# Graph network on eight cores: the first query and key weights issued by ScalarE, and new places for all jobs

## What was changed

The transfer of W_qk pair 0 is taken from SyncE's list and is issued by ScalarE, as the first instruction of its program. All tables of places are new: BEFORE, FIRST, SECOND, LAST and the places of the unit steps and of the weighs. The instructions themselves and their number stay the same; what differs is their order on each engine. In BEFORE the key product now comes before the query product, and the conversion of W_qk pair 1 before the mask rows and both splits. The diff is cut to the tables of BEFORE, the head of those of FIRST, a part of LAST, and the code:

```diff
 BEFORE_JOBS = [
-    (15.954, "mask_rows", 0, 2.232), (22.55, "query", 0, 4.819), (23.564, "key", 0, 7.978)]
+    (10.204, "mask_rows", 0, 4.047), (13.834, "key", 0, 0.984), (21.415, "query", 0, 7.668)]
 
 BEFORE_SIDE = [
-    (1.75, "x_split", 0), (7.551, "x_split", 1), (10.262, "mask_cast", 0), (17.882, "weights", 0),
-    (29.665, "weights", 1)]
+    (1.508, "x_split", 0), (4.275, "x_split", 1), (9.085, "mask_cast", 0), (9.64, "weights", 0),
+    (12.3, "weights", 1)]
 
 FIRST_JOBS = [
-    (0.578, "key", 1, 2.118), (2.592, "query", 1, 0.114), (4.258, "query", 2, 1.662), (4.51, "value", 0, 3.394),
-    (5.955, "att_product", 0, 2.125), (7.561, "value", 1, 1.518), (9.687, "key", 2, 1.295),
...
+    (0.066, "query", 1, 0.576), (1.984, "key", 1, 0.675), (4.511, "query", 2, 0.887), (5.137, "value", 0, 1.471),
+    (6.089, "value", 1, 2.077), (6.602, "value", 2, 1.902), (8.745, "value", 3, 3.555),
...
 FIRST_SIDE = [
-    (0.392, "weights", 2), (0.648, "edge_exp", 0), (1.338, "edge_sum", 0), (1.641, "pair_masks", 0),
-    (1.923, "edge_mask", 0), (2.158, "weights", 3), (2.505, "weights", 4), (5.319, "edge_sum", 1),
-    (5.725, "edge_exp", 1), (6.683, "hop_constants", 0), (7.22, "edge_mask", 1), (7.244, "edge_exp", 2),
...
+    (0.238, "edge_sum", 0), (0.395, "edge_exp", 0), (0.457, "weights", 2), (0.582, "weights", 3),
+    (1.015, "pair_masks", 0), (2.086, "hop_constants", 0), (2.188, "weights", 4), (5.83, "edge_sum", 1),
+    (6.206, "edge_exp", 1), (6.267, "edge_mask", 0), (7.328, "edge_exp", 2), (7.332, "edge_mask", 1),
...
 LAST_SIDE = [
...
-    (13.677, "edge_score", 0), (13.727, "alpha_exp", 0), (14.051, "late_moments1", 0), (14.204, "edge_score", 1),
-    (14.309, "edge_score", 2), (14.356, "alpha_exp", 1), (14.513, "late_normalize1", 0), (14.843, "edge_score", 3),
-    (15.208, "alpha_mult", 1), (16.583, "alpha_split", 0), (16.713, "alpha_mult", 2), (17.745, "alpha_exp", 2),
-    (18.084, "alpha_low", 0), (18.219, "alpha_low", 1), (18.58, "alpha_split", 1), (18.733, "alpha_low", 2),
...
+    (12.441, "late_hop1_split", 1), (14.964, "late_moments1", 0), (15.122, "alpha_mult", 1),
+    (15.588, "edge_score", 0), (15.673, "edge_score", 1), (15.993, "edge_score", 2), (16.104, "alpha_exp", 0),
+    (16.464, "alpha_exp", 1), (16.8, "edge_score", 3), (17.155, "alpha_mult", 2), (17.98, "late_moments1", 1),
+    (18.097, "alpha_exp", 2), (18.344, "alpha_low", 0), (18.669, "alpha_low", 1), (18.958, "alpha_split", 0),
...
@@ -621,8 +622,9 @@
             sp.sem_inc(out_stored.sem, 16)
             load_x_turned(0)
             for i in range(HT):
-                sp.dma_start(raw_weights[i], w_qk[i].rearrange("p (t n) -> p t n", t=KT)).then_inc(qkv_loaded[i], 16)
-                if i == 0:
+                if i > 0:
+                    sp.dma_start(raw_weights[i], w_qk[i].rearrange("p (t n) -> p t n", t=KT)).then_inc(qkv_loaded[i], 16)
+                else:
                     sp.dma_start(mask_row_u8[:, :], nodemask.rearrange("(a b) n -> a (b n)", a=1)).then_inc(mask_loaded, 16)
             load_adj(0)
             sp.dma_start(raw_v, w_v.rearrange("p (t n) -> p t n", t=KT)).then_inc(qkv_loaded[HT], 16)
@@ -944,6 +946,7 @@
 
         @block.scalar
         def _(act):
+            act.dma_start(raw_weights[0], w_qk[0].rearrange("p (t n) -> p t n", t=KT)).then_inc(qkv_loaded[0], 16)
 
             def weights_high(i):
```

More of the change, by code:

```diff
@@ L44 @@
-    (5.955, "att_product", 0, 2.125), (7.561, "value", 1, 1.518), (9.687, "key", 2, 1.295),
-    (10.031, "value", 2, 2.214), (11.139, "value", 3, 1.919), (16.314, "query", 3, 1.902), (19.15, "key", 3, 2.365),
-    (25.209, "key", 0, 2.313), (25.537, "query", 0, 3.745)]
+    (0.066, "query", 1, 0.576), (1.984, "key", 1, 0.675), (4.511, "query", 2, 0.887), (5.137, "value", 0, 1.471),
+    (6.089, "value", 1, 2.077), (6.602, "value", 2, 1.902), (8.745, "value", 3, 3.555),
+    (9.333, "att_product", 0, 2.332), (11.632, "key", 2, 4.379), (18.056, "query", 3, 1.694),
@@ L48 @@
+    (19.332, "key", 3, 3.936), (25.566, "key", 0, 2.679), (27.852, "query", 0, 2.334)]
 FIRST_SIDE = [
-    (0.392, "weights", 2), (0.648, "edge_exp", 0), (1.338, "edge_sum", 0), (1.641, "pair_masks", 0),
-    (1.923, "edge_mask", 0), (2.158, "weights", 3), (2.505, "weights", 4), (5.319, "edge_sum", 1),
-    (5.725, "edge_exp", 1), (6.683, "hop_constants", 0), (7.22, "edge_mask", 1), (7.244, "edge_exp", 2),
-    (7.834, "edge_exp", 3), (8.943, "edge_sum", 2), (9.833, "edge_mask", 2), (10.57, "setup_hop12", 0),
@@ L53 @@
[L53 to L57, removed]
@@ L59 @@
-SECOND_JOBS = [
[L60 to L65, removed]
@@ L67 @@
-SECOND_SIDE = [
[L68 to L79, removed]
@@ L81 @@
-LAST_JOBS = [
-    (0.155, "late_hop12", 0, 3.739), (0.268, "late_hop12", 1, 4.215), (0.635, "late_hop12", 2, 4.111),
-    (2.249, "late_hop12", 3, 3.12), (3.39, "out_product", 0, 2.901), (3.447, "out_product", 1, 3.768),
[9 rows of a table removed]
-LAST_SIDE = [
-    (3.59, "head_split", 2), (5.777, "head_half", 0), (6.261, "head_half", 1), (6.663, "stats0", 0),
-    (6.83, "moments0", 0), (8.299, "normalize0", 0), (8.484, "stats0", 1), (8.845, "moments0", 1),
-    (9.557, "alpha_mult", 0), (9.653, "normalize0", 1), (9.861, "late_hop1_split", 0), (9.885, "late_hop1_split", 1),
-    (13.677, "edge_score", 0), (13.727, "alpha_exp", 0), (14.051, "late_moments1", 0), (14.204, "edge_score", 1),
-    (14.309, "edge_score", 2), (14.356, "alpha_exp", 1), (14.513, "late_normalize1", 0), (14.843, "edge_score", 3),
-    (15.208, "alpha_mult", 1), (16.583, "alpha_split", 0), (16.713, "alpha_mult", 2), (17.745, "alpha_exp", 2),
-    (18.084, "alpha_low", 0), (18.219, "alpha_low", 1), (18.58, "alpha_split", 1), (18.733, "alpha_low", 2),
-    (19.386, "alpha_exp", 3), (19.719, "alpha_split", 2), (19.774, "alpha_mult", 3), (20.053, "alpha_low", 3),
[7 rows of a table removed]
@@ L111 @@
-UNITS_FIRST = [
[L112 to L117, removed]
@@ L119 @@
-UNITS_SECOND = [
-    (0.202, "score", 0), (0.24, "score", 2), (1.528, "max", 0), (1.531, "max", 1), (3.009, "exp", 0),
-    (3.062, "exp", 1), (3.187, "inverse", 0), (3.211, "max", 2), (3.282, "inverse", 1), (3.338, "max", 3),
-    (3.821, "scale", 0), (3.988, "scale", 1), (4.072, "exp", 2), (4.649, "turn", 0), (4.806, "turn", 1),
-    (4.871, "exp", 3), (5.017, "inverse", 2), (5.222, "inverse", 3), (6.036, "scale", 2), (6.36, "scale", 3),
-    (6.725, "take", 0), (7.138, "turn", 2), (7.174, "take", 1), (7.184, "turn", 3), (8.635, "take", 2),
-    (8.735, "take", 3)]
+    (0.238, "edge_sum", 0), (0.395, "edge_exp", 0), (0.457, "weights", 2), (0.582, "weights", 3),
@@ new lines @@
+    (1.015, "pair_masks", 0), (2.086, "hop_constants", 0), (2.188, "weights", 4), (5.83, "edge_sum", 1),
+    (6.206, "edge_exp", 1), (6.267, "edge_mask", 0), (7.328, "edge_exp", 2), (7.332, "edge_mask", 1),
+    (10.007, "edge_sum", 2), (10.059, "edge_exp", 3), (10.373, "edge_mask", 2), (10.527, "edge_sum", 3),
+    (10.616, "setup_out", 0), (12.043, "edge_mask", 3), (13.521, "keep_value", 0), (14.18, "setup_out", 1),
+    (14.409, "pair_masks", 4), (15.702, "setup_out", 2), (18.39, "setup_hop0", 0), (19.405, "add_bias", 0),
@@ new lines @@
+    (20.132, "head_split", 0), (21.699, "x_split", 0), (22.46, "add_bias", 1), (23.374, "x_split", 1),
+    (25.768, "add_bias", 2), (26.574, "setup_out", 3), (27.088, "setup_hop0", 1), (27.271, "head_split", 1),
+    (28.333, "add_bias", 3), (30.942, "setup_hop12", 0), (31.717, "setup_hop12", 1)]
+SECOND_JOBS = [
+    (0.382, "value", 0, 1.299), (2.26, "query", 1, 2.124), (4.121, "value", 1, 0.523), (5.702, "key", 1, 2.238),
+    (5.993, "out_product", 0, 2.173), (8.816, "value", 2, 1.506), (10.606, "value", 3, 3.287),
+    (12.035, "out_product", 1, 0.37), (13.329, "x1_transpose", 0, 1.326), (14.01, "query", 2, 1.543),
+    (14.403, "key", 2, 2.136), (16.571, "x1_transpose", 1, 1.034), (17.831, "hop0", 0, 1.783),
+    (18.786, "hop0", 1, 0.911), (19.502, "query", 3, 0.917), (19.996, "hop0", 2, 0.313), (20.302, "hop0", 3, 0.126),
+    (21.082, "source_score", 0, 1.344), (23.989, "key", 3, 0.548)]
@@ new lines @@
+SECOND_SIDE = [
+    (0.203, "head_split", 2), (0.698, "edge_exp", 0), (2.021, "edge_mask", 0), (2.113, "edge_exp", 1),
+    (2.19, "edge_sum", 0), (5.319, "edge_exp", 2), (5.418, "edge_mask", 1), (5.482, "edge_sum", 1),
+    (6.331, "head_split", 3), (6.502, "edge_mask", 2), (8.478, "edge_sum", 2), (8.711, "stats0", 0),
+    (9.43, "edge_exp", 3), (9.863, "moments0", 0), (11.403, "edge_mask", 3), (11.553, "normalize0", 0),
+    (11.613, "edge_sum", 3), (12.685, "stats0", 1), (12.884, "moments0", 1), (14.167, "normalize0", 1),
+    (17.804, "head_split", 0), (19.357, "add_bias", 0), (19.997, "keep_value", 0), (22.769, "edge_score", 0),
+    (22.773, "edge_score", 1), (22.838, "edge_score", 2), (23.539, "alpha_exp", 0), (23.646, "alpha_exp", 1),
+    (24.383, "alpha_mult", 0), (24.411, "alpha_split", 0), (24.919, "edge_score", 3), (25.661, "alpha_exp", 2),
```

(32 more changed lines are left out.)

## What the kernel has to compute

```python
# layer 0: 8 heads of 64, m2 = mask_i & mask_j
q, k, v = split(x @ W_qkv)
attn = softmax(where(m2, q @ k.T / 8, -big)) * 0.33
attn = attn + 0.33 * where(m2, adj, 0) + 0.33 * exp(-where(m2, adj, big))
x = layernorm(x + (attn @ v) @ W_out + b_out)
# layer 1
Xw = x @ Wv
e = leaky_relu(Xw @ aw[:256] (by receiver) + Xw @ aw[256:] (by sender))
alpha = adj * exp(e);  T = alpha / rowsum(alpha)
H = x @ Wk[0] + T @ x @ Wk[1] + T @ T @ x @ Wk[2]
x = layernorm(x + relu(H))
```

## Baseline

| | |
|---|---|
| time of the kernel, median of 3 runs | 197.75 us (197.0 to 198.48) |
| time of the profiled execution | 197.84 us |
| its span on the slowest core (core 1) | 196.1 us |
| spans of the eight cores | 194.0 to 196.1 us |
| mean granted TensorE clock, by core | 0.988 to 0.994 of full speed |
| busy share of the span: TensorE, VectorE, ScalarE, GpSimd | 94%, 83%, 68%, 47% |
| chain that ended last: TensorE, issue, VectorE, DMA | 76%, 8%, 5%, 4% |

### Its profile

One profiled execution on the slowest core, in us unless ns is written; L12 is line 12 of the kernel. 1 busy time (PEld: TensorE's weight loads), 2 busy tenths in 40 slices (PEclk: granted clock), 3 DMA queues, 4 the chain that ended last, 5 costly groups with the idle time before them and its releaser, 6 DMA issues.

```text
span 196.1 us, 4003 instructions; the slowest of 8 cores (194.0 to 196.1 us)
## 1 busy us (share of the span) xinstructions
PE 184.2 (94%) x1322; PEld 149.0 (76%) x1322; DVE 161.8 (83%) x523; ACT 134.2 (68%) x294; POOL 92.4 (47%) x108
## 2 busy tenths in 40 slices
PE   7679999999999999999999999999999999999850
PEld 7567787767768668688878696766878999979850
DVE  1257899989999999697999999998682879996873
ACT  4379996987989989664668885997951232484533
POOL 1028948675665235720615253779900110367164
PEclk9999999999999999999999999999999999999997
DMA  5896973000000000000000300000000000000023
GB/s 129 230 356 184 289 212 105 3 0 0 3 2 0 0 0 3 0 5 2 2 0 0 110 0 5 0 0 3 0 0 3 2 0 0 3 2 0 3 81 133
DMA packets 8422, 9.17 MB, mean 47 GB/s; under 512 B 1361, under 2 KB 7122, under 8 KB 8402
## 3 DMA queue, kind: packets, MB, share of 16 engines
q1 hardware_dynamic: 8402, 8.92, 15.0%
HBM read 7.87 MB, written 1.05 MB: 45 GB/s over the span
## 4 chain that ended last, share of the span: by engine, by line
PE 76%; issue 8%; DVE 5%; DMA 4%; ACT 3%; POOL 3%; SPq 0%; POOLq 0%; ACTq 0%
PE turned_bank L886 16%; PE out_bank L909 14%; PE job_bank L876 13%; PE job_bank L665 9%; PE job_bank L667 9%; PE job_bank L666 9%; DMA adjacent<-in_W_qk_dram 4%; PE job_bank L736 2%; PE job_bank L738 1%; PE job_bank L737 1%; POOL rstd L1376 1%; PE turned_bank L909 1%; DVE hop L1307 1%; POOL edge L547 1%; ACT mask_in L1029 1%
## 5 line engine op out<-in xcount | busy, mean ns | idle before, releaser
L1396 POOL TENSOR_TENSOR probs<-probs,row_inv 128x512 f32<-128x512 f32 x32 | 33.9, 1062 | 34.9 <-DVE row_inv L1176 34.8
L1167 DVE CUSTOM_DVE_ANT_0 probs<-job_bank,column_bias,row_neg_scale 128x512 f32<-128x512 f32 x64 | 46.8, 747 | 2.9 <-issue 2.9
L1102 ACT ACTIVATE probs<-probs,exp_bias 128x512 f32<-128x512 f32 x64 | 45.6, 714 | 1.8 <-DVE exp_bias L1167 1.7
L1185 DVE TENSOR_TENSOR turned<-turned_bank,edge_sent 128x512 f32<-128x512 f32 x64 | 41.2, 682 | 2.8 <-PE turned_bank L886 1.3
L886 PE MATMUL turned_bank<-ident,probs 128*128 128x128 f32 x256 | 34.1, 276 | 0.0
L886 PEld LDWEIGHTS turned_bank<-ident,probs 128*128 128x128 f32 x256 | 28.5, 141 | 7.3 <-issue 5.5
L1110 ACT ACTIVATE probs<-probs,row_inv 128x512 f32<-128x512 f32 x32 | 23.0, 718 | 6.8 <-DVE row_inv L1176 6.5
L909 PE MATMUL out_bank<-turned,value 128*64 128x256 f32 x192 | 22.7, 384 | 0.0
L1376 POOL TENSOR_TENSOR rstd<-var,neg_half 128x1 f32<-128x1 f32 (+1 forms) x12 | 7.8, 651 | 23.2 <-DVE var L1195 23.2
L909 PEld LDWEIGHTS out_bank<-turned,value 128*64 128x64 f32 x192 | 13.0, 137 | 7.2 <-issue 1.5
L547 POOL TENSOR_TENSOR edge<-edge,adjacent 128x512 f32<-128x512 f32 x8 | 10.4, 1294 | 15.4 <-ACT edge L1057 15.4
(11 more groups left out here) (210 smaller groups left out, 484.1 us busy)
## 6 DMA issues: line engine op xcount, KB each, us to landing
adjacent<-in_adj_t_dram SPq DMA_DIRECT2D x4, 512.0 KB, 9.5
x_turned<-in_x_t_dram SPq DMA_DIRECT2D x4, 256.0 KB, 6.2
adjacent<-in_W_qk_dram SPq DMA_DIRECT2D x4, 256.0 KB, 7.2
mix<-in_x_dram SPq DMA_DIRECT2D x2, 512.0 KB, 5.0
edge<-in_W_v_dram SPq DMA_DIRECT2D x1, 512.0 KB, 9.8
hop<-in_L_gnn_W_out_dram SPq DMA_DIRECT2D x1, 512.0 KB, 11.4
out_dram<-y SPq DMA_DIRECT2D x1, 512.0 KB, 3.0
out_dram<-adjacent SPq DMA_DIRECT2D x4, 128.0 KB, 1.9
```

The source lines that it names most:

```text
L1102: nc.scalar.activation(half, half, ACT.Exp, bias=exp_bias[:, u % STATS:u % STATS + 1], scale=-1.0, accum_out=row_sum[:, i:i + 1]).then_inc ...
L1167: nc.vector.tensor_tensor_reduce(out=unit_probs(s, u), in0=bank[plan.bank["score", u]][:, :], in1=column_bias[:, :], scale=row_neg_scale[: ...
L1185: nc.vector.tensor_tensor(turned[:, u % 2, :, i * P:(i + 1) * P], turned_bank[u % 2][:, :].rearrange("p (j i) -> p j i", j=NT), receivers( ...
L1396: nc.gpsimd.tensor_tensor(half, half, row_inv[:, i:i + 1].broadcast_to([P, N]), ALU.mult).then_inc(probs_written[u % NT].sem, 1)
```

## Measured

Slower: a run takes 0.89% more time than it did.

The kernel got slower. Over 20 runs of each, before and after on the same chip, the median went from 196.96 us (196.43 to 199.64) to 199.44 us (197.39 to 224.12), and the ratio is 1.0089 with a 95% interval of 1.0065 to 1.0113, that is 1.3 to 2.2 us more on 196.96. The median of the 18 is 199.32 us, 1.2% above 196.96.

What follows compares the result with a forecast made beforehand. It took TensorE to wait for data up to the first scores, then to be always busy with VectorE close behind. Gains of 2.0 us at the start and 0.3 us from reordering went into the predicted 195.4 us, range 193.7 to 197.3.

Steps and rivals of the forecast that it cites:

- Pair 0 lands early and is no longer the last to arrive: Start: W_qk pair 0, issued by ScalarE at about 0.8 us, should no longer be the last data to arrive.
- The mask cast ends at 7.06, so the conversion starts at 7.1 and TensorE begins 1.7 us sooner: Start, ScalarE: pair 0's conversion moves from 8.98 to 7.1, 1.9 us; TensorE, free since 7.96, can begin 1.7 us sooner.
- The wait of 1.70 us for pair 0 is what the start is bounded by: Ahead of the first product: TensorE waits 1.70 us because pair 0, issued at 1.76, lands only at 8.98.
- The first scores come 1.4 us sooner, and the second query product fills the 1.1 us wait ahead of them: Up to the first scores, 14.55 us before: 1.4 sooner, up to 1.1 filled; 1.4 to 2.8 us, taken as 2.0.
- The rest, a reordering, is worth 0.3 us: After the start: same work reordered, 0.3 us gained, mostly from value products and mask work that come earlier.
- A sum of durations at full clock: Whole kernel: gains of 2.0 us at the start and 0.3 us for the rest, with no term for the clock.
- If x or late constants hold things up, about 199.0 us: Counter-case: delayed data, late constants or GpSimd cost 2 to 3 us, start gain lost; slower by over 1%: chance 0.06.

## Afterwards

### Why the prediction was wrong

It forecast 195.4 us, the kernel faster by some 2 us, and the measured median was 199.44 us against 196.96 before, ratio 1.0089. The main cause is that the early transfer of W_qk pair 0, the first query and key weights, holds back the transfers of x: they take 3.5 to 5.3 us from issue to landing, before 2.7 to 3.4. The cast of the mask row stands behind the conversion of x in ScalarE's list, so the mask row reaches TensorE late and TensorE idles after its warm-up. On some cores this is followed by some 3 to 7 us at half clock: 18 of 154 cores of the changed kernel have a mean clock below 0.9865, 9 of 312 of the unchanged one, and since the slowest of eight cores counts, 12 of 18 executions have a long core, one of 196.8 us or more.

Two runs show it. With the transfer alone, and the old tables, the median undisturbed execution (all cores at a mean clock of at least 0.97) took 199.28 us against 196.91 (ratio 1.008, 1.0049 to 1.0111), about as much over as the whole change, 199.32 against 196.96; there a core that had waited 2.1 us ran at half clock until 16 us and took 198.8 us instead of some 194.8. An earlier, smaller run of the same kernel, with 7 undisturbed executions, gave only 1.0009 (0.9945 to 1.0073). With the whole change and 12 more transposes in the warm-up, which only fill the wait, low clocks went from 18 of 154 cores to 1 of 48; that kernel still took 198.18 us, since its warm-up itself ends later. In the one profiled execution of the changed kernel no clock fell, so that its long cores come from the start is concluded from these runs and not seen in a trace of its own.

Point by point:

- *Pair 0 lands early and is no longer the last to arrive.* Right: it lands at 5.5 us, before at 8.98, each on the slowest core.
- *The mask cast ends at 7.06, so the conversion starts at 7.1 and TensorE begins 1.7 us sooner.* This is the step that failed. The times of x and of the mask row were taken from the old trace as if they didn't depend on the moved transfer. The second half of x was converted by 6.85 us on the mean core instead of 5.16, the cast ended at 8.68 instead of 7.06 on the slowest core, and the first product started at 8.65 instead of 8.47 on the mean: 0.2 us later and not 1.7 sooner. The prediction named a delay of x or of the mask row as its strongest way to the other side, but left it out of the sum. The Trainium skill, "Trainium Kernel Development and Optimization", section Key Constraints, says that transfers issued by SyncE, ScalarE and GpSimd all run on the same 16 DMA engines and interleave, and that several issuers save only issue time. The trace agrees that they share: x took up to 5.3 us instead of up to 3.4. But more than issue time moved: on the slowest cores pair 0 took 4.7 us from issue to landing instead of 7.2, and here the measurement decides.
- *The wait of 1.70 us for pair 0 is what the start is bounded by.* Read on one core only, the slowest of the profiled execution. On three other cores TensorE waited 1.0 to 1.5 us for the mask row, whose own transfer came 0.7 to 2.3 us late for the cast, and on four it hardly waited; their first product started at 7.5 to 9.3 us with no help from pair 0.
- *The first scores come 1.4 us sooner, and the second query product fills the 1.1 us wait ahead of them.* The wait is gone, but the scores come no sooner, at 14.63 us on the slowest core, before at 14.55. The sum was also too wide at its upper end: 2.8 us fits 1.7 + 1.1, although the gain at the first scores had just been put at 1.4, and 1.4 + 1.1 is 2.5. And a wait came back at 20 us: the bias sum and constants, moved forward, hold VectorE for 2.15 us and TensorE waits 1.2 to 1.6 us for k_lo, the low part of the second key product, on all eight cores. With them moved back the median undisturbed core took 194.9 us instead of 195.3. The prediction named the early bias sum as a risk but put nothing for it into the sum, though its place in the table was in plain sight.
- *The rest, a reordering, is worth 0.3 us.* From the first product to the end the mean core takes 186.5 us, before 186.3: nothing gained.
- *A sum of durations at full clock.* No term stood for the clock. The profile before showed 1.00 at the start on every core, with waits of up to 1.7 us there, and the prediction took it as given. One execution was not enough to read that from: three of 32 undisturbed executions of the unchanged kernel have a long core.
- *If x or late constants hold things up, about 199.0 us.* This comes near the measured 199.44, but partly by luck: it was made up of 2 to 3 us of waits, while the executions without a long core lost 0.8 us, and the rest came from the clock, for which it had no price.

The new tables alone lose too, by the ratio 1.0072 (1.0037 to 1.0107), with a median undisturbed execution of 197.77 us against 196.91, a median core of 195.0 us against 194.5 and, on two traced cores, a k_lo wait of 2.8 and 2.9 us followed by half clock. The two losses don't add up to more than the whole change shows; that the slowest of eight cores counts only once is a likely reason. What share of the change's long cores comes from the second place wasn't measured; with the longer warm-up, which leaves a wait of 1.2 us there as it was, one core of 48 was below 0.9865, which suggests that it is small.

### What to carry to other kernels

Moving a transfer forward can move those beside it back, here x by 1.7 us on the mean core: before pricing it, list what lands in the same few microseconds, and which in-order list each of them heads. Read the start on every core and not on the slowest alone, and compare the spans and clocks of all executions, as a loss of this kind can be absent from the one execution that is profiled. Where TensorE waits for data after a warm-up, a wait of 1.3 to 2.1 us may cost more than itself: here one of 2.1 us ended in a core 4.0 us behind the median one.

### What the runs showed of the hardware

- The granted clock of TensorE fell to half (1.2 GHz) after waits of 1.3, 1.4, 1.5 and 2.1 us for the mask row and of 2.8 and 2.9 us for k_lo, and stayed there for some 3 to 7 us, although TensorE was busy again. It doesn't always fall, and the length of the wait didn't decide it: waits of 1.7 us in the unchanged kernel, 1.9 us in the changed one, 1.9 us with the early constants moved back and 2.07 us with the transfer alone left it at 1.00. The Trainium skill, "TensorE: Matmul & The Clock Gate", section What's actually happening, describes a gate that passes half of the clock pulses in its idle state, set by how busy the array has been recently, with a timing that doesn't start with the kernel; that like waits end differently agrees with it.
- A 256 KB transfer issued by ScalarE at the same time as SyncE's two of x landed within 3.0 to 4.8 us, and those of x took 3.5 to 5.3 us instead of 2.7 to 3.4.
- VectorE instructions of 8 columns beside GpSimd's two-input subtraction took 1.23 to 1.28 us instead of 0.16, and a 256-column addition 1.40 instead of 0.42. The Trainium skill, "Advanced Engine Details and Errata", section GPSIMD Details, says that GpSimd shares a read and a write interface with VectorE, and conflicts with VectorE instructions that have two inputs in SBUF or run in a mode with two ports. The addition has two such inputs, and its 1.40 us agrees; in which mode the small ones ran, the trace doesn't show.
